# The tile of block sums laid out feature first in two graph-convolution stages

## The edit

The tile `sums` goes from (kernel point, node, feature) to (kernel point, feature, node). The products then read 126 neighbouring elements instead of 126 elements that lie 64 (mid) or 32 (last) elements apart. The eviction reads the bank, which is still node first, with a step of 64 or 32 elements, and writes runs of 6 elements with 126 elements from run to run.

```diff
--- before.py
+++ after.py
@@ -1212,7 +1212,7 @@
     t.uv = sb("uv", [P, GB, KS, KS])
     t.bas = [sb(f"bas{g}", [P, GB, K]) for g in range(NGR)]
     t.mixed = [sb(f"mixed{g}", [P, GB, NB, fi]) for g in range(NGR)]
-    t.sums = sb("sums", [K, CN, fi])
+    t.sums = sb("sums", [K, fi, CN])
     return t
 
 
@@ -1431,8 +1431,8 @@
                         act.wait_ge(sum_done, s * BPC + (b + 1))
                         if b == 0 and not first:
                             act.wait_ge(out_done, s)
-                        nc.scalar.copy(t.sums[:, b * NB:(b + 1) * NB, :].rearrange("k n f -> k (n f)"),
-                                       bank[b % 3][0:K, 0:NB * HID]).then_inc(sum_set, 1)
+                        nc.scalar.copy(t.sums[:, :, b * NB:(b + 1) * NB],
+                                       bank[b % 3][0:K, 0:NB * HID].rearrange("k (n f) -> k f n", n=NB)).then_inc(sum_set, 1)
                         if b == GB + 2 and i is not None:
                             weights(i)
 
@@ -1472,7 +1472,7 @@
                     pe.wait_ge(acc_set, s)
                 for i in range(HID):
                     at = i % 2 * HID
-                    last = nc.tensor.matmul(bank[3][at:at + HID, 0:CN], k.w[0:K, i, :], t.sums[:, :, i],
+                    last = nc.tensor.matmul(bank[3][at:at + HID, 0:CN], k.w[0:K, i, :], t.sums[:, i, :],
                                             start=(i < 2), stop=(i >= HID - 2))
                 last.then_inc(out_done, 1)
 
@@ -2097,8 +2097,8 @@
                         act.wait_ge(sum_done, s * BPC + (b + 1))
                         if b == 0 and not first:
                             act.wait_ge(out_done, s)
-                        nc.scalar.copy(t.sums[:, b * NB:(b + 1) * NB, :].rearrange("k n f -> k (n f)"),
-                                       bank[b % 3][0:K, 0:NB * FEAT]).then_inc(sum_set, 1)
+                        nc.scalar.copy(t.sums[:, :, b * NB:(b + 1) * NB],
+                                       bank[b % 3][0:K, 0:NB * FEAT].rearrange("k (n f) -> k f n", n=NB)).then_inc(sum_set, 1)
                     if g == 0:
                         one_hots_out(s + 1)
 
@@ -2141,7 +2141,7 @@
                     pe.wait_ge(acc_set, s)
                 for i in range(FEAT):
                     at = i % 4 * FEAT
-                    last = nc.tensor.matmul(bank[3][at:at + FEAT, 0:CN], wt[:, i, :], t.sums[:, :, i],
+                    last = nc.tensor.matmul(bank[3][at:at + FEAT, 0:CN], wt[:, i, :], t.sums[:, i, :],
                                             start=(i < 4), stop=(i >= FEAT - 4))
                 last.then_inc(out_done, 1)
```

## The computation

```python
def spline_conv(x, row, col, basis, idx, W, b):
    """out[i] = 1/|N(i)| * sum_{j in N(i)} sum_s b_s(u_ij) * x[j] @ W[k_s] + b.
    x: [N, Fin], W: [K, Fin, Fout]."""
    ...
    msg = jnp.einsum('es,eso->eo', basis, gathered)
    out = jax.ops.segment_sum(msg, row, num_segments=N)
    deg = jax.ops.segment_sum(jnp.ones_like(msg[:, 0]), row, num_segments=N)
    return out / jnp.maximum(deg, 1.0)[:, None] + b
...
h = jax.nn.elu(spline_conv(h, row, col, basis, idx, stn1_w, stn1_b))
h = jax.nn.elu(spline_conv(h, row, col, basis, idx, stn2_w, stn2_b))   # 64 -> 64, stage mid
...
return x + spline_conv(h, row, col, basis2, idx2, conv_w, conv_b)      # 32 -> 32, stage last
```

## The kernel as it stood

| | before |
| --- | --- |
| time, median of 3 | 2996.87 us |
| the profiled execution: its time, its span | 3000.2 us, 2998.4 us |
| busy: PE, VectorE, ScalarE, GpSimd | 63%, 59%, 20%, 64% |
| stage mid, first to last of its products | 1296 to 2146 us |
| stage last, first to last of its products | 2324 to 2981 us |
| from 1700 to 2050 us: PE busy, VectorE, ScalarE, GpSimd | 349.43, 222.08, 107.30, 206.07 of 350 us |
| granted TensorE clock in that stretch | 1.00 |
| from 2450 to 2700 us: PE busy, GpSimd, clock | 161.12, 191.07 of 250 us, 0.78 |
| the gather in stage last: GpSimd busy, idle ahead of it | 518.1 us, 284.7 us (278.3 us of it "issue") |
| the block sums of two groups in stage mid: 28 instructions for 14 banks | 9.19 us |
| a plain VectorE comparison of 128x252 in stage mid | 423 ns |
| one run of 64 product instructions in stage last | 5.52 us |
| chain of waits, followed from the end | GpSimd gather of stage last 10% of the span, its products 1% |

### Profiler output for the unedited kernel

How to read it: one execution, slowest core, us unless ns; L and a number is a source line. 1 busy time by engine, 2 the same in 40 slices (tenths; PEclk the granted TensorE clock), 3 DMA queues, 4 the chain that set the end, 5 groups by cost and what they waited for, 6 DMA issues and landing times. The chain is left out here.

```text
span 2998.4 us, 50351 instructions
## 1 busy us (share of the span) xinstructions
PE 1886.4 (63%) x13294; PEld 1406.5 (47%) x13294; DVE 1773.0 (59%) x5870; ACT 591.5 (20%) x1584; POOL 1913.2 (64%) x1908
## 2 busy tenths in 40 slices
PE   5401000137665665389999999999892666666666
PEld 5301000136554555255555566666662455555555
DVE  6887666714444444466666666666365666666664
ACT  1000000001111111123332233322112222222221
POOL 0177777766777777786666566666004777777773
PEclk9999999997777777599999999999855887778777
DMA  4642222001000000122222222222101111111111
GB/s 141 223 120 81 81 81 81 3 5 46 18 17 17 17 16 16 38 49 50 48 58 48 45 48 46 47 46 47 43 1 16 17 18 18 18 17 18 18 18 14
DMA packets 194792, 130.99 MB, mean 44 GB/s; under 512 B 136212, under 2 KB 169891, under 8 KB 194533
## 3 DMA queue, kind: packets, MB, share of 16 engines
q1 hardware_dynamic: 127502, 71.60, 9.1%
q0 software_dynamic: 59744, 36.22, 7.8%
q10 hardware_dynamic: 7476, 22.46, 2.3%
HBM read 102.39 MB, written 30.61 MB: 44 GB/s over the span
## 5 line engine op out<-in xcount | busy, mean ns | idle before, releaser
L1384 POOL DMA_INDIRECT mid_rows<-h1rows,next_index x525 | 538.1, 1025 | 303.6 <-issue 158.8
L2070 POOL DMA_INDIRECT last_rows<-node,next_index x525 | 518.1, 987 | 284.7 <-issue 278.3
L476 POOL DMA_INDIRECT edges<-rec,srow x392 | 400.5, 1022 | 256.3 <-issue 128.9
L1010 POOL DMA_INDIRECT drows<-load,posd x425 | 438.7, 1032 | 141.9 <-issue 120.1
L1475 PE MATMUL mid_bank<-mid_sums,w 125*64 125x126 f32 x3200 | 458.4, 472 | 7.4 <-ACT mid_sums L1434 7.4
L2132 PE MATMUL last_bank<-last_mixed,last_bas 128*125 128x192 f32 x1050 | 292.9, 454 | 246.2 <-DVEq L2210 246.2
L2132 PEld LDWEIGHTS last_bank<-last_mixed,last_bas 128*125 128x125 f32 x1050 | 261.3, 273 | 276.8 <-issue 248.8
L1464 PE MATMUL mid_bank<-mid_mixed,mid_bas 128*125 128x384 f32 x1050 | 354.2, 494 | 37.8 <-DVEq L1569 37.8
L1475 PEld LDWEIGHTS mid_bank<-mid_sums,w 125*64 125x64 f32 x3200 | 289.7, 164 | 169.6 <-ACT mid_sums L1434 15.4
L1434 ACT COPY mid_sums<-mid_bank 125x384 f32<-125x384 f32 x525 | 251.6, 479 | 322.8 <-PE mid_bank L1464 317.7
L533 PE MATMUL sort_bank<-pg_hi,hist 75*128 75x7 bf16 x784 | 43.7, 168 | 393.0 <-DVEq L719 393.0
(11 more groups left out here) (341 smaller groups left out, 2475.9 us busy)
## 6 DMA issues: line engine op xcount, KB each, us to landing
blkrow<-key_rows SPq DMA_DIRECT2D x28, 896.0 KB
drow<-drows ACTq DMA_DIRECT2D x26, 798.0 KB
lorow<-key_rows SPq DMA_DIRECT2D x28, 525.0 KB
drows<-empty_d SPq DMA_DIRECT2D x1, 10773.0 KB, 63.8
slots<-edges SPq DMA_DIRECT2D x546, 4.0 KB
mid_rows<-h1rows,next_index POOLq DMA_INDIRECT x525
last_rows<-node,next_index POOLq DMA_INDIRECT x525, 2.4
drows<-load,posd POOLq DMA_INDIRECT x425, 2.2
```

Of the source, the lines that this page charges most:

```text
L476: nc.gpsimd.indirect_dma_start(edges_dram[:, :], bass.IndirectOffsetOnAxis(ap=srow[h][:, t:t + 1], axis=0), rec[h][:, t, :], None, bounds_ ...
L1010: nc.gpsimd.indirect_dma_start(drows_dram[:, :], bass.IndirectOffsetOnAxis(ap=posd[g][:, b:b + 1], axis=0), load[g][:, b, :], None, bounds ...
L1384: nc.gpsimd.indirect_dma_start(rows[g][:, b, :], None, h1_dram[:, :], bass.IndirectOffsetOnAxis(ap=t.index[g][:, b:b + 1], axis=0)).then_i ...
L2070: nc.gpsimd.indirect_dma_start(rows[g][:, b, :], None, node3_dram[:, :], bass.IndirectOffsetOnAxis(ap=t.index[g][:, b:b + 1], axis=0)).the ...
```

## Expected

TensorE was taken to bound stage mid, with GpSimd's gathers limiting the gain. Section savings of 12 x 4.5 + 13 x 4.9 = 118 us, plus a few us in stage last, gave 2880 us, range 2820 to 2960 us.

## On the chip

Faster: a run takes 3.2% less time than it did.

The kernel takes 2899.47 us after the change (median of 4 runs, 2897.73 to 2902.19) against 2995.47 us before in the same comparison: a ratio of 0.968, with a 95% interval of 0.9668 to 0.9692. That is 96 us less. It was forecast faster, at 2880 us, with a range of 2820 to 2960 us.

What follows compares the result with a forecast made beforehand.

Steps and rivals of the forecast that it cites:

- The bound and the direction: Stage mid: TensorE bounds sections of 33.55 and 35.41 us, the stepped stream explains 143 ns a product; faster at 0.87.
- The new length of the products: Stage mid, TensorE: contiguous products at 75 to 115 ns each, 10 to 15 us a section, 4 to 8 us less.
- the next bound: Stage mid after the change: GpSimd's 21 gathers, some 27.8 us, allow sections of about 29 and 30.5 us.
- a little on top: Stage mid, GpSimd: index copies and landings add a little, not sized, to the gathers' some 27.8 us.
- the floor: Stage mid: 21 gathers a section on GpSimd, 1.025 us each plus 0.30 us of issue, some 27.8 us.
- The eviction's turn: ScalarE's eviction of 479 ns grows by 200 ns, some 0.17 us are free, the sums stay near their pace.
- The way to the other side: Eviction about 1.1 us, ScalarE binds a section's sums at 23 instead of 14 us, about 3120 us; slower at 0.09.
- Stage last: GpSimd's gather holds the chain, products (5.5 us in 27) have slack; only a few us, from the last section's end.

## Looking back

### Why the prediction was right, and what it mis-sized

**The main cause.** A section of the 64-feature stage ran at TensorE's pace, and 18.4 of its 34.7 us were 128 product instructions that read one float32 in 64, one every 143 ns. Reading neighbours they come every 55 ns, 7.1 us a section, and the kernel went from 2995.5 to 2899.5 us. With only the eviction turned and the read left stepped it took 2995.54 us; with only the read made contiguous, 2894.67 us. So the read is the whole cause.

**The bound and the direction were right.** The prediction said that TensorE bounds this stage and that the stepped read explains the 143 ns. A stream with a step of 2 float32 had a median duration of 274 ns against 271 ns contiguous, one with a step of 4 took 404 ns, one with a step of 64 473 ns. That fits a cost which begins where two neighbours no longer share 16 bytes; a step of 3 and the same step in both stages were not tried.

**The new length of the products was set too high.** The prediction put an instruction at 75 to 115 ns and the products at 10 to 15 us; they measured 55 ns and 7.1 us. It allowed too little for the two column positions. With all products at one position they came every 108 ns, 13.8 us a section. The error did not move the time, since that run took 2901.4 us against 2899.5 us with the change. With 13.8 us of products TensorE was busy for 299.6 of 300 us, with 7.1 us for 255.9 of 300 us. Of the 11.3 us a section that TensorE gave up, 3.6 us arrived, and the rest was beyond what the section could use.

**The step that failed: the next bound.** The prediction took GpSimd's 21 gathers (about 28 us) with a little on top, and said 29 and 30.5 us a section in the two loops, 118 us in all. Measured were 29.7 us (without the first distance, 38 us before and after) and 31.7 us, 96 us in all. It did not look at SyncE's queue. Per section that queue reads 21 starts into registers (11.9 us), issues 21 copies (17.6 us), waits for them to land (2.2 us) and only then loads the next slots: 31.7 us, and less in every fourth section, where the reads take 9.0 us. Before the change it had 79 us of waiting to spare in 22 sections, 3.6 us in each, and 3.6 us is what a section gained on average; after it, none but the landings, and a slot load goes out every 31.16 us. ScalarE's index copies waited 153 us for these loads, against 5 us before, and held back the evictions behind them. With the 21 copies made one DMA the changed kernel took 2872.7 us; the same edit on the kernel before took 3005.5 us, 11 us more than its comparison. So the queue holds the time only since the change, and making it short brought 27 us. The edit also put other edges into the slots; the gathers took 1.033 us against 1.038 us, so the data isn't what made GpSimd's loop shorter.

**Behind that queue.** With it out of the way the first loop took 28.2 us a section (27.9 us with the first distance), GpSimd's 21 gathers, as the prediction had the floor. The second loop stayed at 30.8 us, in what reads as a ring through the reload of the attention rows, VectorE, TensorE and ScalarE. The prediction's 30.5 us for this loop came near that by the gathers and not by this ring, so it came near by luck. The ring was read from a trace and not tested.

**The eviction's turn.** The prediction allowed 200 ns more an eviction, by likeness to a stepped write on VectorE, and said that the sums would stay near their pace. It was 11 ns (490 against 479 ns), with a read from PSUM at a step of 64 float32 and writes in runs of 6. The way to the other side that it named, an eviction of 2.4 ns an element that binds the sums and a time of 3120 us, did not come. VectorE's price for a step said nothing about ScalarE's.

**Stage last.** The prediction gave it a few us, since GpSimd's gather holds its sections. Its products fell from 5.5 to 1.9 us a section, and from its first products to the end it lost 4.1 us, 3.6 of them in the last section's products. That was right.

### What to carry to other kernels

Lay a float32 tile out so that TensorE's moving operand is read at step 1 or 2, and let the eviction do the turn: here it cost ScalarE 11 ns an eviction. Before such a gain is counted, write down the pace of every queue that serves the loop, the DMA-issuing one with its register reads and landings too: a queue shows no busy time in the table of engines, and the wait that it has left says how far the others can speed up (3.6 us a section here, and 3.6 us a section arrived). Once another queue sets the pace, further gains on the engine that was the bound bring little: products of 7.1 instead of 13.8 us a section were worth 2 us.
